# Fused layernorm, latent attention and routed gate: which engine zeroes the causal triangle, and in which order the tiles are copied

### Which function is being tuned?

```python
xn = layernorm(x)
q  = (xn @ wq)                       # 8 heads, 2 groups of 4
k  = (xn @ wk_down) @ wk_up          # one per group, through 32 latent columns
v  = (xn @ wv_down) @ wv_up
scores = where(causal, q @ k.T * HEAD_DIM**-0.5, lowest)
s  = (softmax(scores) @ v).reshape(...) @ wo
sel = argmax(router(xn[:, -1, :]))   # one expert for each sequence
h  = gelu(xn @ W1[sel] + b1[sel])
g  = silu(xn + 0.3 * ((h @ W2[sel] + b2[sel]) @ Wo + bo))
out = x + s * g
```

### Which lines change?

It acts in both stages. In the first stage GpSimd's two additions for `xb` (of batch `s - 4`) come ahead of the variance and its root (of batch `s`). In the second stage the mask product of parts 1 (tiles 1 and 4) is left out on TensorE, and GpSimd writes zeros into half of each of these tiles: the first 128 queries of both heads. ScalarE's copies of tiles 1 and 4 now wait for that. ScalarE copies tile 2 where it copied tile 0, and the other way round; the order in which GpSimd and VectorE count the copies (`ROUNDED`) goes with it.

```diff
-        ROUNDED = (1, 0, 2, 3, 4, 5)
+        ROUNDED = (1, 2, 0, 3, 4, 5)
...
+        CUT = (1, 2, 4, 5)
+
+        def zeroed(b, t):
+            return len(CUT) * b + CUT.index(t) + 1
...
             def step1(s, o, w, looped):                      # GpSimd
+                b = s - 4
+                if live(b, looped):
+                    c = b % CYC
+                    pool.wait_ge(xn_ok, b + o + 1)
+                    pool.wait_ge(wsel_ld[c], 16 * (uses(b, w, CYC) + 1))
+                    if b >= 2:
+                        pool.wait_ge(z_ok, b + o - 1)
+                    for j in range(TB):
+                        last = nc.gpsimd.tensor_tensor(xb[:, b % 2, j, :], xn[:, c, j, :], wsel[:, c, B2O_AT:B2O_AT + D], ALU.add)
+                    last.then_inc(xb_ok, 1)
                 b = s
...
-                b = s - 4
-                if live(b, looped):
...
-                    last.then_inc(xb_ok, 1)
...
-                    tile = probs[:, t, :].rearrange("p (h q) -> p h q", h=R)
+                    heads = R if t % 3 == 2 else 2
+                    tile = probs[:, t, :].rearrange("p (h q) -> p h q", h=heads)[:, :, 0:128]
                     nc.gpsimd.affine_select(out=tile, in_=tile, compare_op=ALU.is_ge, fill=0.0, base=0,
-                                            pattern=[[0, R], [1, 128]], channel_multiplier=-1).then_inc(causal_ok, 1)
+                                            pattern=[[0, heads], [1, 128]], channel_multiplier=-1).then_inc(causal_ok, 1)
...
                 if live(s - 5, looped):
                     remainder(s - 5, 1)
+                    cut(s - 5, 4)
                     remainder(s - 5, 2)
                     cut(s - 5, 5)
...
                 if live(s - 4, looped):
+                    cut(s - 4, 1)
                     cut(s - 4, 2)
...
-                    if t % 3 == 2:                           # ScalarE, leading
-                        act.wait_ge(causal_ok, 2 * (b + o) + t // 3 + 1)
+                    if t in CUT:
+                        act.wait_ge(causal_ok, zeroed(b + o, t))
...
                 if live(s - 5, looped):
-                    leading(s - 5, 2)
+                    leading(s - 5, 0)
                     exponent(s - 5, 5)
                     leading(s - 5, 3)
...
                 if live(s - 4, looped):
-                    leading(s - 4, 0)
+                    leading(s - 4, 2)
...
-                    if kb == 0:                              # TensorE, shifted
+                    if part == 1:
+                        mm(at[:, :], keys, q_stack[0:KM, 2 * part:2 * part + 2, c, g, :], start=True, stop=True).then_inc(st_ps, 1)
+                    elif part == 0:
                         mm(at[:, :], keys, q_stack[0:KM, 2 * part:2 * part + 2, c, g, :], start=True, stop=False)
```

### What does the profiler show before the change?

How to read it: one execution, slowest core, us unless ns; L and a number is a source line. 1 busy time by engine, 2 the same in 40 slices (tenths; PEclk the granted TensorE clock), 3 DMA queues, 4 the chain that set the end, 5 groups by cost and what they waited for, 6 DMA issues and landing times.

```text
span 437.0 us, 15069 instructions
## 1 busy us (share of the span) xinstructions
PE 390.9 (89%) x4741; PEld 324.2 (74%) x4772; DVE 337.3 (77%) x860; ACT 325.5 (74%) x718; POOL 289.3 (66%) x364
## 2 busy tenths in 40 slices
PE   3788889999996889999999999999999999998974
PEld 2776878888883567788788887888787888876763
DVE  4066887887867699788878887888788888887882
ACT  2224656667662688999899889988998899878880
POOL 4024556666640177878887888788878887878641
PEclk9996999999998899999999999999999999999986
DMA  4706434444314333423434334234333343342111
GB/s 142 218 1 200 141 127 168 157 166 147 139 67 106 74 77 73 111 81 85 108 75 113 97 76 126 82 78 109 92 95 86 83 120 93 77 116 63 47 52 48
DMA packets 49401, 45.02 MB, mean 103 GB/s; under 512 B 5923, under 2 KB 38484, under 8 KB 49364
## 3 DMA queue, kind: packets, MB, share of 16 engines
q1 hardware_dynamic: 49364, 44.55, 35.6%
HBM read 11.80 MB, written 4.19 MB: 37 GB/s over the span
## 4 chain that ended last, share of the span: by engine, by line
PE 45%; POOL 17%; issue 15%; DVE 11%; DMA 4%; SPq 4%; ACT 2%; POOLq 1%; DVEq 1%; ACTq 0%
POOL big L481 13%; PE bank L1085 7%; PE bank L1068 5%; PE bank L1112 4%; PE bank L1136 4%; PE bank L1138 3%; PE bank L1137 3%; PE bank L1087 3%; DVE neg_max L823 2%; DVE stats L636 2%; DMA x_store<-L_ffn_W 2%; PE bank L1113 2%; PE bank L1116 1%; PE bank L1097 1%; DVE mv L652 1%
## 5 line engine op out<-in xcount | busy, mean ns | idle before, releaser
L481 POOL TENSOR_TENSOR big<-big 128x512 f16<-128x512 f32 x120 | 149.9, 1259 | 41.8 <-issue 38.9
L823 DVE TENSOR_REDUCE neg_max<-bank 128x2 f32<-128x512 f32 (+1 forms) x192 | 130.3, 683 | 26.4 <-PE bank L1087 25.1
L562 ACT ACTIVATE big<-bank 128x512 f32<-128x512 f32 x192 | 111.9, 593 | 17.5 <-PE bank L1113 16.7
L571 ACT CAST big<-big 128x512 f16<-128x512 f32 x192 | 117.3, 613 | 4.9 <-PE bank L1138 2.1
L1085 PE MATMUL bank<-k_stack,q_stack 96*128 96x128 f16 (+1 forms) x512 | 73.8, 249 | 5.0 <-DMA q_stack<-q_lo 2.4
L1136 PEld LDWEIGHTS bank<-v_w,big 128*128 128x128 f16 x768 | 61.1, 96 | 21.6 <-POOL big L481 9.5
L1136 PE MATMUL bank<-v_w,big 128*128 128x33 f16 x768 | 68.4, 178 | 9.4 <-POOL big L481 6.8
L470 POOL TENSOR_SCALAR_AFFINE_SELECT big<-big 128x512 f32<-128x512 f32 x64 | 56.1, 877 | 28.9 <-ACT big L562 28.9
L1138 PE MATMUL bank<-v_w,big 128*128 128x33 f16 x768 | 67.9, 178 | 0.0
L1137 PE MATMUL bank<-v_w,big 128*128 128x32 f16 x768 | 67.9, 178 | 0.0
L1137 PEld LDWEIGHTS bank<-v_w,big 128*128 128x128 f16 x768 | 60.2, 96 | 0.8
(11 more groups left out here) (167 smaller groups left out, 814.4 us busy)
## 6 DMA issues: line engine op xcount, KB each, us to landing
big<-big SPq DMA_DIRECT2D x32, 321.0 KB, 2.5
q_stack<-q_hi SPq DMA_DIRECT2D x64, 128.0 KB, 2.5
x_in<-L_attn_x SPq DMA_DIRECT2D x32, 128.0 KB, 2.2
q_stack<-q_lo SPq DMA_DIRECT2D x64, 64.0 KB, 2.2
x_in<-L_attn_x SPq DMA_DIRECT2D x16, 256.0 KB, 3.1
out<-zth SPq DMA_DIRECT2D x16, 256.0 KB, 3.2
v_w<-v_all SPq DMA_DIRECT2D x16, 132.0 KB, 2.1
k_stack<-k_parts SPq DMA_DIRECT2D x30, 64.0 KB, 2.1
```

Source lines behind the costliest of these rows:

```text
L481: nc.gpsimd.tensor_tensor(p_lo[:, b % 2, t, :], probs[:, t, :], p_hi[:, b % 2, t, :], ALU.subtract).then_inc(lo_rest, 1)
L562: nc.scalar.activation(probs[:, t, :], bank[4 + t % 2][:, :], ACT.Exp).then_inc(exp_ok, 1)
L571: nc.scalar.copy(p_hi[:, b % 2, t, :], probs[:, t, :]).then_inc(p_hi_ok, 1)
L823: nc.vector.tensor_reduce(neg_max[:, b % 2, blk, R * g + heads.start:R * g + heads.stop], bank[2 + u % 2][:, :].rearrange("p (h k) -> p h ...
```

### How long did it take before?

| | |
|---|---|
| median of three runs | 436.0 us |
| the profiled execution's own time | 438.74 us |
| its span in the trace | 437.0 us |
| TensorE (PE) products busy | 390.9 us, 89% |
| VectorE (DVE) busy | 337.3 us, 77% |
| ScalarE (ACT) busy | 325.5 us, 74% |
| GpSimd (POOL) busy | 289.3 us, 66% |
| chain that ended last | PE 45%, POOL 17%, issue 15%, DVE 11% |
| TensorE's waits for the line of `remainder`, 200 to 380 us | 5.1 us in 20 times |
| GpSimd's wait for VectorE ahead of the variance (first stage) | 53.8 us in 32 times |

### What was predicted before the run?

A new GpSimd-ScalarE loop was to bound the second stage: 0.42 + 2.8 + 0.42 + 5.72 = 9.36 us, cut to 9.15 us. Over 29 steps that adds 11 us, less at most 1 us in the first stage: 446 us, range 432 to 456 us.

### What happened to the run time?

Change in run time: +3.0%.

The kernel takes 448.27 us, the median of four runs from 446.95 to 450.47 us, against 436.16 us for the kernel before on the same chip. The ratio is 1.0297, with a 95% interval from 1.0224 to 1.0371: the change made it slower by 3%. The profiled execution has a span of 448.6 us.

A forecast was written before the change was run, and what follows sets the result against it.

The forecast's parts named there:

- The loop of the second stage: Second stage: zeroing tile 1, ScalarE through tile 4's exponential, zeroing tile 4, GpSimd to its last subtraction; 9.36 us a step.
- ScalarE's stretch: Second stage, ScalarE from its copy of tile 1 to the end of the exponential of tile 4: 2.8 us.
- the last stretch: Second stage, GpSimd from the subtraction of tile 2 to the end of the last subtraction: 5.72 us.
- The quarter of the slow spells that was let go: Second stage: some 0.9 us of the 9.36 us were slow GpSimd instructions; dropping a quarter left 9.15 us a step.
- The gain of the first stage: First stage: TensorE fills it, so making GpSimd's additions for xb earlier gives no more than 1 us.
- The loss of the second stage: Second stage: 0.38 us more a step over 29 full steps, making 11 us.
- The strongest way to the other side: Second stage: slow spells vanish, loop falls to 8.4 us, TensorE gains 0.22 and 0.25 us: 424 us; over 1% faster: 0.14.

The follow-up runs named there:

- the sums alone: Kernel before with only GpSimd's two first-stage additions for xb moved ahead of the variance and its root: 427.13 us, ratio 0.9785.
- the second-stage part alone: Changed kernel with GpSimd's first-stage order put back, variance and root ahead of the two additions for xb: 458.27 us, ratio 1.0498.

### Why was the prediction right in its total, and where its terms were off?

The prediction gave 446 us, and 448.27 us was measured. The direction and its main cause were right: with the zeroing of tiles 1 and 4 moved to GpSimd, a loop closes, and the step of the second stage grows from 8.78 to 9.38 us. The loop runs from GpSimd's last subtraction over its zeroing of tile 1, ScalarE's copy of that tile and all that ScalarE does up to the exponential of tile 4, GpSimd's zeroing of tile 4, and its work up to the last subtraction of the next step. What shows it is one run in which all four zeroings stayed on GpSimd, in their places, and only ScalarE's copies of tiles 0 and 1 were exchanged, with two of GpSimd's subtractions to fit. GpSimd was busy 309.0 us there, as with the change (308.8 us), and the kernel took 433.9 us in place of 448.27 us. With the sums alone and no zeroing moved it took 427.13 us, so 14.4 us of the 21.1 us that moving the zeroing and exchanging the copies cost beside the sums are this loop. Of the remaining 6.8 us, a step of 8.94 in place of 8.79 us makes some 4 us: in every step GpSimd still waits 0.88 us for ScalarE's copy of tile 2, which comes behind GpSimd's own zeroing, and by the trace that shorter loop turns in 8.9 to 9.0 us. In the profiled executions the second stage also began 2.6 us later (125.85 against 123.23 us); the cause of that is open, and the change's own exchange of the copies of tiles 0 and 2 was not run alone.

Point by point:

- **The loop of the second stage.** The prediction put 0.42 us, 2.8 us, 0.42 us and 5.72 us together, 9.36 us in all. The trace after has 0.41 us for the zeroing of tile 4, 2.86 us for ScalarE's stretch (260.25 to 263.11 us), 5.61 us for the last stretch, and 9.38 us for the mean step. The sum of the rows was right.
- **The quarter of the slow spells that was let go.** This step failed: it took 0.21 us off the sum for no reason of the rows. The last stretch became shorter by 0.11 us only. The slow spells stayed: the last subtraction took 1.60 us, against 1.61 us before and 1.15 us for a quick one, and the full-tile zeroing took 1.09 us, against 1.18 us before and 0.63 us when it runs undisturbed. In both kernels VectorE's subtraction of a probability tile runs beside that zeroing (in the trace of the kernel before, both start at 267.26 us; in the one after, it starts 0.19 us ahead of the zeroing). The Trainium skill, GPSIMD Engine Reference, section "Specifications", says that GpSimd's memory interfaces are shared with VectorE and contend with VectorE's instructions that read two inputs from SBUF. The trace agrees, with 1.09 to 1.18 us against 0.63 us.
- **The gain of the first stage, "no more than 1 us".** This step failed by far: it said that TensorE fills that stage. With the sums alone ahead of the variance the kernel took 427.13 us, 9.4 us less than before. TensorE is busy there, 92.25 of 104 us between 33 and 137 us, but a loop set the pace: VectorE's aggregate, GpSimd's variance, root and sums, VectorE's addition for `z`, one turn in 2.81 us. The table of the profile before showed one half of it, GpSimd's 53.8 us of waits ahead of the variance, one in each of 32 batches, and the prediction took no account of it. That wait alone is no proof: in the kernel after it is still there, 45.5 us in 32 times. What went with the change is the other half, VectorE's wait ahead of its addition for `z`, which needs the sums: 12.2 us in 23 times between 40 and 130 us before, and after only 1.9 us in 5 times, for TensorE.
- **The loss of the second stage, 11 us.** It was 21.5 us: with the second-stage part alone the kernel took 458.27 us. Of it 0.60 us over 29 steps make 17.4 us; the prediction had 0.38 us. The other 4 us lie in the draining end: from GpSimd's 25th output sum in that stage, at 382.39 us before and at 396.55 us with that part alone, to the end there are 54.6 us before and 60.6 us then, of which three more full steps explain 1.8 us. The last two batches have no subtractions on GpSimd, but still wait for its zeroing. TensorE's granted clock is also lower there, 0.72 on average from 424.20 us to the end (457.1 us) against 0.78 from 410.00 us to the end (437.0 us) before. Which of the two makes the 4 us was not tested.
- **The strongest way to the other side, 424 us.** It had the slow spells vanish and TensorE collect 0.22 us a step. With tile 1 masked by TensorE again, the loop was open and the full-tile zeroing took 0.64 us, yet the step stood at 8.81 us and the kernel at 430.53 us. The one mask product that TensorE saved in each step there did not shorten it. GpSimd then waits 0.96 to 1.11 us for VectorE's gate product, which comes behind a search for maxima that waits for TensorE's scores; that this is what holds the step is read from the trace and not shown by a run.

So the mechanism was right, but that the total came out within 2.3 us was luck, as two errors had opposite signs: about 10 us too little loss in the second stage, and about 8 us too little gain in the first.

### What carries over to other kernels?

In a software pipeline with a fixed order on every engine, follow each new wait round until it comes back to the same instruction one step later, and add up the durations on the way: a turn longer than the present step is the new step, even where every engine on it stands still for a part of the time. Do it in every stage that the change touches, also where one engine looks full. A wait that repeats in each batch, like GpSimd's for VectorE's aggregate, says where to look, and no more: that one was still there when the loop was open. Look whether the two engines wait for each other. Work that is moved to an engine with spare time should be put where nobody on the loop waits for it: here exchanging two copies in ScalarE's order, with two subtractions to fit, was worth 14.4 us.

### What did the runs show of the hardware that was not expected?

GpSimd's busy time for the same instructions changed more with the order of the program than with 64 further zeroings. With all 128 zeroings it was busy 308.8 us in the kernel after and 286.3 us in the one that zeroes tile 1 ahead of the last subtraction, which is less than the 289.3 us of the kernel before with 64 zeroings. Between 200 and 380 us its subtractions took 1.27 us on average in the kernel after and 1.15 us in the other. The full-tile zeroing of tile 5 shows it best: in the kernel after it starts at 264.73 us and takes 1.09 us, beside this subtraction of VectorE:

```profile
264.54 0.77 DVE L824 TENSOR_TENSOR big<-big 128x512 f16<-128x512 f32 x1
```

In the kernel that zeroes tile 1 ahead of the last subtraction, VectorE's subtraction starts at 270.08 us, 0.39 us behind the zeroing:

```profile
269.69 0.64 POOL L476 TENSOR_SCALAR_AFFINE_SELECT big<-big 128x512 f32<-128x512 f32 x1
```

That VectorE's subtraction makes the difference is read from what runs at the same time; no run moved it alone.

A half tile of 128x256 elements took 0.41 us and a full one of 128x512 took 0.63 us where nothing collided, so a half tile costs two thirds of a full one.
